# Three stages of a two-layer kernel in one block, with each stage's first step woven into the last step before it

### What is the reference?

```python
h = _layernorm(x) * (1 + ca) + sa;  x = x + ga * softmax_attention(h)          # 16 heads
h = _layernorm(x) * (1 + cb) + sb;  x = x + gb * experts(h)
# experts: sigmoid gate, 4 of 8 groups, 8 of 32 experts, plus a shared expert, 64 hidden features each:
#   out += w[e] * ((silu(h @ wg[e].T) * (h @ wu[e].T)) @ wd[e].T)
h = _layernorm(x) * (1 + ca) + sa;  x = x + ga * linear_attention(h)
#   q, k, v = split(h @ Wqkv + b); q, k lose their mean; q2 = l2norm(q*q / sum), k2 = l2norm over tokens
#   ((v + q2 @ (k2.T @ v) / sqrt(N)) @ Wln + bln)
h = _layernorm(x) * (1 + cb) + sb;  x = x + gb * slots(h)
#   xn = rms_norm(h); logits = xn @ rms_norm(slot_embeds).T        (512 slots)
#   dispatch = softmax over slots' axis, combine = softmax over all slots
#   combine @ (gelu((dispatch.T @ xn) @ w1) @ w2)
```

### What was edited?

1. The three stages share one block and one set of PSUM tensors: `a`, `b`, `c` of two banks, `y` and `o` of one. Where a stage takes over a bank, it waits for the semaphore of the last reader in the stage before. The slots' larger SBUF tiles are laid over the experts' (`sg`, `su`, `aw`, `aw_hi`, `aw_lo`) and over linear attention's `wka`.
2. The folding of linear attention's weights moves: the PE products and ScalarE copies for `wvl`, `bq` and `rows8` into the last window of softmax attention; `pick0`, `bias` zeroes and the 128x1024 product into `wka` to GpSimd at the start of the experts; the rest to pairs 20 and 24 of the experts. `wka`'s product is GpSimd's now instead of VectorE's, and the rounding copy of `pick` is ScalarE's.
3. The first step of linear attention is written into the end of the experts' loops.
4. In linear attention the transposes of step q+1 come ahead of the products of step q, and the first window of the slots (norm, tokens, logits, maxima) is written into the last step.

```diff
-        experts(nc, T, A, loads, sems)
-        linear_attention(nc, T, gate_rows, sems)
-        slots(nc, T, out, sems)
+        with ExitStack() as own:
+            shapes = {"a": [P, 2, 512], "b": [P, 2, 512], "c": [P, 2, 512], "y": [P, 512], "o": [P, 512]}
+            banks = {n: own.enter_context(nc.psum_tensor("t_" + n, shape, F32)) for n, shape in shapes.items()}
...
+            linear = linear_attention(nc, T, gate_rows, banks, own, sems)
+            slot = slots(nc, T, out, banks, own, sems)
+            linear.slots, slot.linear = slot, linear
+            experts(nc, T, A, loads, banks, own, sems, linear, slot)
 # attention, last window, PE
+                    if n == 10:
...
+                        nc.tensor.transpose(ring[0][:, 0, 0:D], T["wqkv"][:, 2 * D:3 * D], T["ident"][:, :])
+                        nc.tensor.matmul(ring[0][:, 0, D:D + 1], bqkv[0:1, 0:D], T["ones"][0:1, 0:1], start=True, stop=True).then_inc(later["wv_ps"], 1)
...
+                    if n == 13:
+                        pe.wait_ge(later["wvt"], 2)
+                        nc.tensor.matmul(ring[0][:, 1, 0:D], wvt[:, :], T["wln"][:, :], start=True, stop=True).then_inc(later["wvl_ps"], 1)
 # experts, GpSimd
+            linear.pool_weights(pool)
+            slot.pool_begin(pool)
             for n in range(PAIRS):
...
                 low(n)
+            linear.pool(pool)
+            slot.pool(pool)
 # experts, VectorE, in the loop over pairs, behind the weighting
+                if n == 20:
+                    linear.vector_weights(dve)
+                if n == 24:
+                    slot.vector_begin(dve)
+                if n == PAIRS:
+                    linear.vector_stats(dve, 1)
+                if n == PAIRS + 1:
+                    linear.vector_apply(dve, 1)
+                if n == PAIRS + 2:
+                    linear.vector_scaled(dve, 0)
                 if q >= 1 and p == 4:
                     residual(q - 1)
 # experts, ScalarE
+                if n in (20, 24):
+                    linear.scalar_weights(act, n == 24)
+                if n == PAIRS - 1:
+                    linear.scalar_front(act, 0)
+                if n == PAIRS:
+                    linear.scalar_queries(act, 0)
+                if n == PAIRS + 1:
+                    linear.scalar_keys(act, 0)
 # experts, PE
+                if n == PAIRS - 2:
+                    linear.tensor_transposed(pe, 0)
+                if n == PAIRS:
+                    linear.tensor_queries(pe, 0)
+                if n == PAIRS + 1:
+                    linear.tensor_keys(pe, 0)
                 if q >= 1 and p == 3:
                     output(q - 1)
+            linear.tensor(pe)
+            pe.wait_ge(loads["w2"], 16)
+            slot.tensor(pe)
 # linear attention, PE
+    def tensor(pe):
+        tensor_transposed(pe, 1)
+        tensor_states(pe, 0)
+        for q in range(1, STEPS):
+            tensor_queries(pe, q)
+            tensor_keys(pe, q)
+            if q + 1 < STEPS:
+                tensor_transposed(pe, q + 1)
+            else:
+                L.slots.tensor_transposed(pe, 0)
+            tensor_read(pe, q - 1)
+            if q == STEPS - 1:
+                L.slots.tensor_squares(pe, 0)
+            tensor_states(pe, q)
+        L.slots.tensor_gamma(pe, 0)
+        L.slots.tensor_tokens(pe, 0)
+        tensor_read(pe, STEPS - 1)
+        L.slots.tensor_token_logits(pe, 0, 0)
+        L.slots.tensor_token_logits(pe, 0, 1)
+        L.slots.tensor_slot_logits(pe, 0)
 # linear attention, VectorE, end of its list
+        L.slots.vector_norms(dve, 0)
+        vector_kernel_norm(dve, STEPS - 1)
+        L.slots.vector_tokens(dve, 0)
+        vector_kernel(dve, STEPS - 1)
+        L.slots.vector_low(dve, 0)
+        vector_query_sums(dve, STEPS - 1)
+        L.slots.vector_token_maxima(dve, 0)
+        L.slots.vector_slot_maxima(dve, 0)
+        vector_output(dve, STEPS - 1)
 # linear attention, ScalarE: the modulation of step q+1 between the two squarings of step q
+        nc.scalar.activation(k2[:, :, :], ka_ps[:, :, 0:D], ACT.Square).then_inc(s["k2"], 1)
+        if 0 < q and q + 1 < STEPS:
+            scalar_front(act, q + 1)
```

More of the change, by code:

```diff
@@ L127, in network @@
         T["se_lo"] = sb("se_lo", [P, SLOTS], F32R)
+        T["wvl"] = sb("wvl", [P, D])
+        T["bq"] = sb("bq", [P, 1])
+        T["rows8"] = sb("rows8", [B, 3, D])
         T["gb"] = sb("gb", [P, B, D])
@@ L145, in network @@
         T["w2"] = sb("w2", [P, HC, D])
-        experts(nc, T, A, loads, sems)
-        linear_attention(nc, T, gate_rows, sems)
-        slots(nc, T, out, sems)
+        with ExitStack() as own:
+            shapes = {"a": [P, 2, 512], "b": [P, 2, 512], "c": [P, 2, 512], "y": [P, 512], "o": [P, 512]}
+            banks = {n: own.enter_context(nc.psum_tensor("t_" + n, shape, F32)) for n, shape in shapes.items()}
+            T["wka"] = sb("wka", [P, B, 2 * D])
+            T["sg"] = sb("sg", [P, 2, N2])
+            T["su"] = sb("su", [P, 5, N2])
+            T["aw"] = sb("aw", [P, 3, N2])
+            T["aw_hi"] = sb("aw_hi", [P, 4, N2], F32R)
+            T["aw_lo"] = sb("aw_lo", [P, 4, N2], F32R)
+            linear = linear_attention(nc, T, gate_rows, banks, own, sems)
+            slot = slots(nc, T, out, banks, own, sems)
+            linear.slots, slot.linear = slot, linear
+            experts(nc, T, A, loads, banks, own, sems, linear, slot)
+class Stage:
+    pass
 def need(eng, sem, n):
@@ L195, in attention @@
         w1 = tmp("w1", [P, HID])
+        wvt = tmp("wvt", [P, D])
+        bvc = tmp("bvc", [P, B])
         raw = [wmod[:, :, :].rearrange("p l n -> p (l n)"), tmp("raw", [P, (EP // 2 + 1) * P])]
-        slot_sq = tmp("slot_sq", [P, SC, D])
+        slot_sq = raw[1][:, 0:SC * D].rearrange("p (c d) -> p c d", d=D)
         se_t = slot_sq[:, :, :].rearrange("p c d -> p (c d)")
@@ L209, in attention @@
         LATER = ["hi", "lo", "sq", "ss", "sn", "snm", "sr", "slot_n", "slot_ps", "se_t", "w1_hi", "w1_lo", "se_hi", "se_lo",
-                 "mean0", "mean", "centred", "wo_b"]
+                 "mean0", "mean", "centred", "wo_b", "bvc", "wv_ps", "wvt", "wvl_ps", "wvl"]
         FIRST = ["c", "x0", "x1", "x", "wmod_a", "wmod", "wqk", "wv", "rows", "const", "ident0", "vinit", "zero0", "qs0", "cs", "whi", "wlo",
@@ L426, in late @@
                     if n == 0:
+                        dve.wait_ge(later["lo"], 12)
                         nc.vector.tensor_tensor(slot_sq[:, :, :], slot[:, :, :], slot[:, :, :], ALU.mult).then_inc(later["sq"], 1)
@@ L440, in late @@
                                                         ALU.subtract).then_inc(later["centred"], 1)
+                    if n == 3:
+                        nc.vector.tensor_copy(bvc[:, :], T["bv"][:, 0:1].to_broadcast([P, B])).then_inc(later["bvc"], 1)
                     if n == 4:
@@ L605, in window @@
                             exponentials(b, k - LAG)
+                        if b == B and k == 12:
+                            act.wait_ge(later["wv_ps"], 1)
+                            nc.scalar.activation(wvt[:, :], ring[0][:, 0, 0:D], ACT.Copy).then_inc(later["wvt"], 1)
+                            nc.scalar.activation(T["bq"][:, :], ring[0][:, 0, D:D + 1], ACT.Copy).then_inc(later["wvt"], 1)
+                        if b == B and k == 14:
+                            act.wait_ge(later["wvl_ps"], 1)
+                            nc.scalar.activation(T["wvl"][:, :], ring[0][:, 1, 0:D], ACT.Copy).then_inc(later["wvl"], 1)
+                            nc.scalar.activation(T["rows8"][:, :, :], qk[0:B, :, :].rearrange("p a n -> p (a n)")[:, 0:3 * D]
+                                                 .rearrange("p (j d) -> p j d", j=3), ACT.Copy).then_inc(later["wvl"], 1)
                         if b == 0 and k in (4, 7):
@@ L746, in late @@
                         last.then_inc(later["slot_ps"], 1)
+                    if n == 10:
+                        rows = qk[0:B, :, :].rearrange("p a n -> p (a n)")
+                        pe.wait_ge(later["centred"], 4)
+                        nc.tensor.transpose(ring[0][:, 0, 0:D], T["wqkv"][:, 2 * D:3 * D], T["ident"][:, :])
+                        nc.tensor.matmul(ring[0][:, 0, D:D + 1], bqkv[0:1, 0:D], T["ones"][0:1, 0:1], start=True, stop=True).then_inc(later["wv_ps"], 1)
+                        nc.tensor.matmul(rows[:, 0:D], T["ones"][0:1, 0:B], bqkv[0:1, D:2 * D], start=True, stop=True)
+                        nc.tensor.matmul(rows[:, 2 * D:3 * D], T["ones"][0:1, 0:B], T["bln"][0:1, :], start=True, stop=True)
+                        pe.wait_ge(later["bvc"], 1)
+                        nc.tensor.matmul(rows[:, D:2 * D], bvc[:, :], T["wln"][:, :], start=True, stop=True)
+                    if n == 13:
+                        pe.wait_ge(later["wvt"], 2)
+                        nc.tensor.matmul(ring[0][:, 1, 0:D], wvt[:, :], T["wln"][:, :], start=True, stop=True).then_inc(later["wvl_ps"], 1)
```

1724 lines of the change are left out of this document (879 added, 845 removed).

### What did one profiled run look like?

How to read it: one execution, slowest core, us unless ns; L and a number is a source line. 1 busy time by engine, 2 the same in 40 slices (tenths; PEclk the granted TensorE clock), 3 DMA queues, 4 the chain that set the end, 5 groups by cost and what they waited for, 6 DMA issues and landing times. The chain is left out here.

```text
span 601.7 us, 8919 instructions
## 1 busy us (share of the span) xinstructions
PE 515.7 (86%) x3044; PEld 404.6 (67%) x3044; DVE 392.9 (65%) x1048; ACT 307.7 (51%) x509; POOL 165.6 (28%) x180
## 2 busy tenths in 40 slices
PE   4697999999977897999999997688556999999985
PEld 4364766666645685787787885476445888888874
DVE  6877888888775759759869665456433456665441
ACT  2784777777754364474574453323112555444551
POOL 5212221222110445544645564312210110111000
PEclk9998999999996799999999999589756999999999
DMA  3532122222200000000000000000000000000001
GB/s 99 158 96 73 53 84 73 76 78 90 74 2 17 1 1 1 0 2 0 2 1 1 0 2 1 0 1 2 0 0 0 1 2 1 0 0 1 2 25 46
DMA packets 14045, 15.98 MB, mean 27 GB/s; under 512 B 2442, under 2 KB 12212, under 8 KB 14004
## 3 DMA queue, kind: packets, MB, share of 16 engines
q1 hardware_dynamic: 13620, 15.14, 8.0%
q10 hardware_dynamic: 384, 0.33, 0.2%
HBM read 8.10 MB, written 1.06 MB: 15 GB/s over the span
## 5 line engine op out<-in xcount | busy, mean ns | idle before, releaser
L886 POOL TENSOR_TENSOR e_aw_lo<-e_aw,e_aw_hi 128x512 fp32r<-128x512 f32 x68 | 88.4, 1307 | 67.9 <-ACT e_aw_hi L1037 67.8
L473 DVE TENSOR_REDUCE a_mx<-a_ring 128x2 f32<-128x512 f32 x128 | 85.2, 684 | 24.7 <-PE a_ring L673 24.1
L564 ACT ACTIVATE a_pt<-a_st 128x512 f32<-128x512 f32 x128 | 74.1, 596 | 32.6 <-PE a_st L699 30.9
L964 DVE TENSOR_TENSOR e_su<-e_sg,e_u 128x512 f32<-128x512 f32 x68 | 46.5, 684 | 37.9 <-PE e_u L1095 23.2
L673 PE MATMUL a_ring<-a_kblk,a_qs 96*128 96x512 f32 x128 | 63.8, 505 | 5.5 <-DMA a_kblk<-a_qk_lo 2.5
L1032 ACT ACTIVATE e_sg<-e_g 128x512 f32<-128x512 f32 x68 | 40.4, 594 | 54.2 <-PE e_g L1095 54.1
L699 PE MATMUL a_st<-a_qs,a_kblk 128*128 128x256 f32 x256 | 55.1, 299 | 4.6 <-ACT a_qs L556 2.4
L699 PEld LDWEIGHTS a_st<-a_qs,a_kblk 128*128 128x128 f32 x256 | 47.1, 195 | 16.2 <-ACT a_pt L564 7.3
L1037 ACT ACTIVATE e_aw_hi<-e_aw 128x512 fp32r<-128x512 f32 x68 | 42.3, 627 | 24.8 <-DVE e_aw L973 23.2
L973 DVE TENSOR_TENSOR e_aw<-e_su,e_w 128x512 f32<-128x512 f32 x64 | 43.9, 688 | 8.7 <-PE e_w L1104 1.7
L673 PEld LDWEIGHTS a_ring<-a_kblk,a_qs 96*128 96x128 f32 x128 | 25.9, 204 | 26.6 <-DVE a_mx L473 15.1
(11 more groups left out here) (293 smaller groups left out, 1175.9 us busy)
## 6 DMA issues: line engine op xcount, KB each, us to landing
a_qs<-a_qk_hi SPq DMA_DIRECT2D x16, 128.0 KB
a_kblk<-a_qk_hi SPq DMA_DIRECT2D x60, 32.0 KB
a_raw<-in_gu_dram SPq DMA_DIRECT2D x2, 576.0 KB, 3.8
a_qs<-a_qk_lo SPq DMA_DIRECT2D x8, 128.0 KB
a_wmod<-in_gu_dram SPq DMA_DIRECT2D x2, 512.0 KB, 3.6
a_kblk<-a_qk_lo SPq DMA_DIRECT2D x30, 32.0 KB
out_dram<-x SPq DMA_DIRECT2D x1, 896.0 KB, 4.6
x<-in_L_attn_q_dram SPq DMA_DIRECT2D x1, 768.0 KB, 4.3
```

Of the source, the lines that this page charges most:

```text
L473: nc.vector.tensor_reduce(mx[:, qt, g, 2 * ip:2 * ip + 2], ring[k % 2][:, :, :], AX.X, ALU.max).then_inc(s["max"], 1)
L564: nc.scalar.activation(pt[:, g % 2, nt, 2 * ip:2 * ip + 2, :], st[k % 2][:, :, :], ACT.Exp, scale=ATTN_SCALE).then_inc(s["pt"], 1)
L886: nc.gpsimd.tensor_tensor(aw_lo[:, n % HL, :], aw[:, n % AW, :], aw_hi[:, n % HL, :].bitcast(F32), ALU.subtract).then_inc(s["aw_lo"], 1)
L964: nc.vector.tensor_tensor(su[:, n % SU, :], sg[:, n % 2, :], u_ps[n % 2][:, :], ALU.mult).then_inc(s["su"], 1)
```

### What were the times without the change?

| | |
|---|---|
| runs, median (lowest to highest) | 605.43 us (603.68 to 605.63), 3 runs |
| the profiled execution | 603.44 us, span 601.7 us |
| mean granted clock of TensorE | 0.932 |
| PE busy | 515.7 us, 86% |
| VectorE, ScalarE, GpSimd busy | 65%, 51%, 28% |

### Did it help?

| | before | changed |
|---|---|---|
| runs, median (lowest to highest) | 605.53 us (603.68 to 608.67), 4 runs | 581.39 us (578.12 to 582.65), 4 runs |
| the profiled execution, its span | 603.44 us, 601.7 us | 581.36 us, 579.6 us |
| mean granted clock | 0.932 | 0.950 |

A forecast was written before the change was run, and what follows sets the result against it. No engine was taken to bound the kernel where it changes, but two handovers between stages. Terms: 19 + 2 + 17 - 2 - 2 - 4 = 30 us gained, so 575.5 us, range 567 to 586 us.

The forecast's parts named there:

- First handover: From the last expert projection to the queries of linear attention's second step: weaving in step 0 gains 19 us.
- The predicted chain: At the experts' end, VectorE finishes last: waits for GpSimd's rstd, norms, scales, adds the residual; state products near 376 us.
- Later steps of linear attention: Steps after the woven first one each lose an idle gap of 1.1 us before the queries: 2 us gained.
- Second handover: From last state products to maxima correction: read, norm and logits share the stretch, 13 to 14 us, 17 us gained.
- The norm of batch 1: In the slots, this norm now comes behind the maxima and last output on VectorE: 2 us given back.
- Costs elsewhere: Weight folding in attention's last window and at expert pairs 20 and 24 costs about 2 us.
- The clock: It may still fall while PE waits at the handovers, running woven steps at half speed: 4 us lost.
- the two large terms: Gains at the two stage handovers: 19 us into linear attention, 17 us from its last states to the maxima correction.
- The way to a slower kernel that the prediction named: Blocking lists delay low halves or expert tail; TensorE at 1.2 GHz through linear attention, over 30 us more, ending at 608 us.

### Why was the prediction right, and which term was not?

The kernel became 24.1 us faster, from 605.5 to 581.4 us, ratio 0.9606 (0.9576 to 0.9636); 575.5 us was predicted, 30 us faster, with a range from 567 to 586 us. The main cause is the interleaving at the two handovers between stages: with both undone, and the shared block and the early folding of weights kept, the kernel took 600.8 us, so the interleaving carries 19.2 us. Undone one at a time the handovers took 589.3 and 588.9 us. (The differences between two changed kernels, 19.2 us and 8.5 us for each handover alone, are taken from their ratios to the kernel before, timed beside them.) The reduction comes where a stage began with a chain through all engines and nothing beside it: from 430 to 440 us of the kernel before no engine was busy for more than 3.4 us of the 10 us. In what follows the last expert product is the last product of the experts' first projection, and the stretches are those of one profiled execution of each kernel.

1. First handover, 19 us predicted: from the last expert product to the queries of the second step of linear attention. It took 30.5 us before and 11.1 us after, 19.4 us less. The predicted chain is there: VectorE waits for GpSimd's rstd (373.4 to 374.4 us), queued behind the experts' last low half, applies the norm and ends the scaling at 377.3 us, and the state products start at 377.4 us; 376 us was the estimate. It does not end alone. TensorE's own list waits 1.38 us for ScalarE's last expert output and has just reached the state products at that time, so by these rows a faster VectorE chain would have gained nothing. Not all of the 19.4 us is interleaving. With the first step put back behind the experts this stretch took 23.3 us: 12.2 us for the order of the lists, and 7.2 us for the rest, among it the folding and the block's end. That profile is of an execution of 592.8 us, and two of the four took 586.5 us. With both handovers undone the stretch took 20.5 us, so this division holds to about 3 us.

2. Later steps of linear attention, 2 us of gain predicted from the transposes listed a step ahead. This step of the prediction failed in sign: from the queries of step 1 to the states of step 3 the kernel needs 30.0 us instead of 25.7 us, 4.3 us more. By the rows of the changed kernel this is the sum of three things. The idle 1.1 us ahead of the queries went, and with it other gaps: step 1, at the full clock, took 8.2 us from queries to queries instead of 9.9 us, and two such steps would give 3.5 us. TensorE, having run ahead, then stood 3.25 us for the norm of step 3 in front of a read that did not need that norm, 2.8 us longer than its wait at that place in step 1. And the granted clock fell to 1.2 GHz for part of the stretch (0.83 on average, against 1.00 in the kernel before): the read and the states of step 2 took 7.5 us instead of the 4.0 us of step 1, the queries and keys of step 3 4.5 us instead of 3.2 us, 4.8 us together. So the new order about paid for its own wait, and the lower clock is what made a loss of it. The sum of the prediction had no term for the wait and put the lower clock at the handovers only. With the transposes put back behind the states, all else as changed, the stretch was 30.1 us all the same in the profiled execution, the slowest of four, with the 3.25 us wait gone and the clock again at 0.83. The time of that kernel was 577.3 us, ratio 0.9528 (0.9472 to 0.9584), its interval overlapping the changed kernel's: two executions near 574.7 us and two near 580 us. That the early transposes cost time is thus possible and not shown. Moving the statistics behind the key sums on VectorE shortened the wait to 2.61 us and changed nothing in the time (581.5 us). Why the clock falls in these steps in every changed kernel and stayed at 1.00 before stays open.

3. Second handover, 17 us predicted: from the last state products to the first maxima correction. 30.7 us became 16.5 us, 14.3 us less; 13 to 14 us was the estimate for the new stretch. The lower clock is about the size of the difference: the read of step 3 took 3.5 us, where step 1 at the full clock has 1.7 us, and the six products of the token logits 2.7 us, where they would take 1.4 us at the 0.23 us from one to the next that products of this size have at the full clock. That makes 3 us, an estimate from these rows. With window 0 of the slots put back behind linear attention the stretch took 24.9 us, so 8.5 us are the interleaving. The other 5.8 us came with the one block and with the norm of batch 0 and a diagonal moved forward; they were not taken apart.

4. The norm of batch 1, listed behind the last output on VectorE, 2 us given back by the prediction. First to second correction took 21.4 us instead of 18.1 us. With the norm moved ahead of the maxima it took 18.3 us, and the kernel 579.7 us against 581.4 us, with overlapping intervals. The mechanism was right, and the size nearly so; the rest is the clock. At granted clocks of 0.74 and 0.75 the stretch took 19.5 and 20.1 us with the late norm and 18.3 us with the early one, so the norm is worth 1.2 to 1.8 us there. At the 0.61 of the changed kernel it took 21.4 us with the late norm, and at 0.59, with window 0 put back and the norm early, 20.7 us.

5. Costs elsewhere, 2 us from folding the weights early. In attention's last window nothing was lost: the experts' first product of the same kind starts at 189.9 us before and 189.8 us after. Of the experts' pairs one became longer, by 1.6 to 1.8 us in all seven changed kernels, the one in which TensorE waits for VectorE's residual behind the folding (4.37 us instead of 2.77 us in the changed kernel); with 0.4 us for the transposes woven into the last pair that makes the 2 us. The last expert product came only 1.2 us later, with a granted clock of 0.97 instead of 0.95 over the experts.

6. The clock, 4 us for woven steps at half speed. The granted clock rose from 0.932 to 0.950 on average, and the first handover ran at the full clock, but it was below 1.00 in every stretch of 10 us from 390 to 440 us. By the rows above it cost 4.8 us in the later steps, 3 us in the second handover and 1.3 to 1.9 us up to the second correction, and 1.3 us at the end, where eight of the last hidden-layer products take 0.63 us each instead of 0.40 us. That is an estimate of some 10 us where the prediction had 4, and this is the term that was most under-sized. A further 1.4 us lie between the last addition to x and the end (4.9 us instead of 3.5 us). They were not forecast and not followed up.

So the number was met to 6 us because the two large terms held. The way to a slower kernel that the prediction named, in-order lists that block each other, did occur once, as the wait of 3.25 us; the price put on it, over 30 us, was not worked out from rows and did not come.

The Trainium skill, "TensorE: Matmul & The Clock Gate", section "HAM oscillation — how this bites in real kernels", describes waits of TensorE that put it back to the lower clock, so that the work behind them starts slow. The trace agrees in part: the transposes right behind the 3.25 us wait still take 0.66 us, as in the step before, then the read takes 1.49 us instead of 0.95 us and four state products 1.09 us instead of 0.64 us. That this wait is what lowers the clock is not shown, since it fell as well in the kernel without it. The Trainium skill, "Perfetto Trace Analysis", section "Optimization Strategy", says that a kernel whose most-contended engine changes over time may gain from interleaving such regimes. The runs fit that, with 19.2 us for two seams, though what was woven in here were chains in which no engine was saturated. TensorE's share of the span went only from 86% to 88%.

### What carries over to other kernels?

Where one stage follows another, measure from the last saturated instruction of the first to the first saturated one of the second; here that was 30 us twice, and the order of the instruction lists alone was worth 19 us. List work ahead on an engine only if what it waits for is there by then: transposes moved forward made TensorE wait 3.25 us in front of ready work, which took back most of what moving them had gained. Look also at what is pushed to the end of a list, as a norm of 1.3 us (0.47, 0.25 and 0.60 us on VectorE) behind the last output held back the next window by 1.2 to 1.8 us. And price the lower clock over all that follows a change and not only over the instructions that were moved: here it took some 10 us by the estimate above, and 4 us had been set aside.

### What did the runs show of the hardware?

The four executions of the kernel with the transposes put back fall in two pairs, 574.6 and 574.9 us, 579.8 and 580.3 us, and so do those of the kernel with the first handover undone, 586.5 and 586.6 us, 592.0 and 592.8 us. In both the faster pair has the higher mean granted clock (0.965 and 0.959 against 0.957; 0.955 and 0.952 against 0.944).

Profiled executions of kernels that have the same experts' part, but for 0.4 us of woven transposes, reach its last product anywhere from 368.5 to 371.6 us. That goes with the clock: the three that reach it by 369.1 us were granted 0.97 from 185 to 368 us, the four others 0.95. Its falls lie at other places in other kernels: in step 1 of linear attention the last eight products of the states took 1.14 us in the changed kernel and 2.05 us with the transposes put back. Stretches between two lines of one trace, read with the clock granted in them, are therefore a better measure of an edit than the time at which a line starts.

The end of the program, behind the last addition to x, took 4.9 us in the profiles of all seven kernels with the shared block and 3.5 us before; why was not tried.
